# Routed experts with a token table of 224-column rows, its last 64 columns turned twice by TensorE

## Chip, cores and metric

The kernel runs on one core of a Trainium2 chip. The metric is the device time of one launch in microseconds; the median of 3 runs of the kernel before is 3833.64 us (3814.19 to 3846.70).

## The reference

A two-layer vision and text model on 16 samples: a tokenizer with a deformable convolution makes 64 image tokens per sample, 128 text tokens follow, so 16 x 192 = 3072 tokens of D = 192 columns. Each layer adds an attention and a mixture of experts to the residual stream `h`, each on a layer norm of it. The part that matters here is the first mixture of experts, in float32:

```python
glog = xf @ Wg + bg                       # 4 groups, the best 2 kept, softmax over them
elog = einsum('nd,gde->nge', xf, We) + be # 8 experts in each group, the best 4 kept
combine = gw[:, :, None] * ew             # so each token has 2 x 4 = 8 of 32 experts
for g in range(G):
    h = gelu(einsum('nd,edm->enm', xf, W1[g]) + b1[g][:, None, :])   # D = 192 -> 768
    o = einsum('enm,emd->end', h, W2[g]) + b2[g][:, None, :]         # 768 -> D
    y = y + einsum('end,ne->nd', o, combine[:, g, :])
```

The reference computes all 32 experts for all tokens; only 8 of 32 weights in `combine` are not zero for a token.

## The kernel before

The stages follow one another, each a block with its own program for every engine: setup, tokenizer, retention, gates, `slots`, `invert`, `routed` (the first mixture of experts), hyena, attention, second mixture, final norm. Only `invert` and `routed` are touched.

The routed stage computes only the chosen pairs of token and expert. The pairs are sorted by expert and cut into units of 256 slots of one expert (UNIT); there are at most 128 units (UNITS), spare slots pointing at rows of zeros. `slots` computes where each pair goes, and `invert` turns that round into a list of token numbers, `d["slots"]`. Meanwhile SP writes in `invert` the **token table** in HBM: a row per token with the normalised token (192 columns, L983), its last 64 columns once more (L984), and the token's 32 expert weights (L985); ROW is 256 + 32 = 288 columns of 4 bytes. Two DMAs write rows of zeros behind the tokens (L987). The slot list is written last (L990), since it waits for VectorE.

The loop of `routed` runs over 128 units, two per turn, and is pipelined by hand: in step s every engine works for several units, by the number `ahead` in `unit(q, v, ahead)`. The order of each engine's program sets the order of its work:

- SP loads, four units ahead, the list `source` (L1147) and the weights `wa` (the first 128 rows of W1, L1152) and `wb` (its last 64 rows, loaded into both halves of the partitions, L1154), and three ahead `b1` and `wc` (W2, L1166); for the unit behind it loads `target` (L1142).
- GpSimd (POOL) first adds the unit behind (s-1) to the sums in HBM, with two indirect accumulating DMAs (L1111), after the scatters of the unit before it have landed (L1107) and `y` is ready; then it gathers unit s+4 with two indirect DMAs of 128 table rows each (L1122) into `xq`, which has two buffers.
- TensorE does the up-projection of unit s+1 (L1192 to L1196, 6 x 5 matmuls), then the transposes of unit s+2 (L1203, four of 128 x 128, which wait for the gather), then the down-projection of unit s (L1217 and L1219, 12 pairs).
- ScalarE rounds the weights to the fast matmul format (`_hi`), applies GELU (L1245), scales the result by the token's expert weight (`share`, read from the gathered row at L1289), and rounds the transposed tile (L1286, L1287).
- VectorE subtracts the rounded parts from the full numbers (`_lo`: L1310, L1313, L1332, L1338, L1339, L1344) and finishes `y` (L1319).

Products are made in three parts, hi x hi, lo x hi and hi x lo. For the last 64 rows of W1 one array holds the hi part in its upper 64 partitions and the lo part in its lower 64 (`wb_hl`), so that one matmul does two products; for this the transposed tile `gb_hi` has the last 64 columns of the tokens in both halves of the partitions. In the kernel before they come so out of the table: the second transpose turns columns 128 to 256, which hold the 64 columns twice.

Of the kernel before, what the change touches and what calls it, by code (L numbers as in the profile page):

```python
# [21 lines left out]
P = 128  # L22
# [4 lines left out]
D = 192  # L27
D1 = D - P
# [9 lines left out]
NX0 = G0 * E0  # L38
# [830 lines left out]
UNIT = 2 * P  # L869
TILES = PAIRS * 3  # L870
KEPT = 8
ROW = 2 * P + NX0

UNITS = (TILES * P * KEPT - NX0) // UNIT + NX0
UNITS += UNITS % 2
# [86 lines left out]
def invert(k, d, combine, place):  # L962


    nc = k.nc
    S = {n: k.sem("in_" + n) for n in ("counted", "made", "marked", "summed", "chain", "x", "rows")}
    COLS = 2 * UNITS
    with ExitStack() as ctx, nc.Block() as block:  # L968
# [9 lines left out]
        @block.sync  # L978
        def _(sp):
            bias_sync(sp)  # L980
            rows = d["table"][0:TILES * P].rearrange("(t p) d -> p t d", p=P)
            xt = k.xn[:].rearrange("p j t d -> p (j t) d")
            sp.dma_start(rows[:, :, 0:D], xt[:, :, :]).then_inc(S["rows"], 16)  # L983
            sp.dma_start(rows[:, :, D:2 * P], xt[:, :, P:D]).then_inc(S["rows"], 16)  # L984
            sp.dma_start(rows[:, :, 2 * P:ROW], combine[:, :, :]).then_inc(S["rows"], 16)  # L985
            for name, n in (("table", ROW), ("sum", D)):
                sp.dma_start(d[name][TILES * P:TILES * P + 2 * P].rearrange("(p r) d -> p (r d)", r=2),  # L987
                             k.nought[:, 0:2 * n]).then_inc(S["rows"], 16)
            sp.wait_ge(S["made"], 1)
            sp.dma_start(d["slots"], ids[:, :].bitcast(F32)).then_inc(S["rows"], 16)  # L990
            sp.wait_ge(S["rows"], 96)

        @block.gpsimd
        def _(pool):
# [41 lines left out]
def routed(k, d, expert_of):  # L1036
# [10 lines left out]
    nc = k.nc  # L1047
# [7 lines left out]
    UP_BANKS, TURN_BANK, DOWN_BANK = 3, 3, 4  # L1055

    HP, WP = MC // 2, 3
    with ExitStack() as ctx, nc.Block() as block:
# [7 lines left out]

        xq = k.sb(ctx, "ro_xq", [P, 2, 2, ROW])

# [10 lines left out]
        xt = k.xn[:].rearrange("p j t d -> p (j t) d")  # L1079
# [99 lines left out]
        def _(pe):  # L1179
            def step(q, v):  # L1180
                if u := unit(q, v, 1):
                    t, w, n = u
                    pe.wait_ge(S["wa_hi"], t + 1)
                    pe.wait_ge(S["wa_lo"], t + 1)
                    pe.wait_ge(S["wb_lo"], t + 1)
                    pe.wait_ge(S["x"], t + 1)
                    for m in range(MC):
                        ps = k.bank[(w * MC + m) % UP_BANKS][:, 0:UNIT]
                        c = slice(m * P, m * P + P)

                        wait(pe, S["act"], t * MC + (m + 1 - UP_BANKS))
                        nc.tensor.matmul(ps, wa_hi[:, w, c], ga_hi[:, :], start=True, stop=False)  # L1192
                        nc.tensor.matmul(ps, wa_hi[:, w, c], ga_lo[:, :], start=False, stop=False)  # L1193
                        nc.tensor.matmul(ps, wa_lo[:, w, c], ga_hi[:, :], start=False, stop=False)  # L1194
                        nc.tensor.matmul(ps, wb_hl[:, w, c], gb_hi[:, :], start=False, stop=False)  # L1195
                        nc.tensor.matmul(ps, wb_hl[:, w, c], gb_lo[:, :], start=False,  # L1196
                                         stop=True).then_inc(S["up"], 1)
                if u := unit(q, v, 2):
                    t, w, n = u
                    pe.wait_ge(x_in[w], n * 32 + 32)  # L1200
                    for i in range(2):
                        for c in range(2):
                            mm = nc.tensor.transpose(k.bank[TURN_BANK][:, c * UNIT + i * P:c * UNIT + i * P + P],  # L1203
                                                     xq[:, w, i, c * P:c * P + P], k.ident[:, :])
                    mm.then_inc(S["turned"], 1)
                if u := unit(q, v, 0):
                    t, w, n = u
                    pe.wait_ge(S["wc_lo"], t + 1)

                    wait(pe, S["y"], t - 1)  # L1210
                    for i in range(2):
                        ps = k.bank[DOWN_BANK + 2 * w + i]
                        for m in range(MC):
                            if i == 0 and m % 2 == 0:
                                pe.wait_ge(S["h_lo"], t * HP + (m // 2 + 1))
                            hh, hl = (a[:, w, m, i * P:i * P + P] for a in (h_hi, h_lo))
                            nc.tensor.matmul(ps[:, 0:2 * D], hh, wc_hl[:, w, m, :, :].rearrange("p a d -> p (a d)"),  # L1217
                                             start=(m == 0), stop=False)
                            mm = nc.tensor.matmul(ps[:, 0:D], hl, wc_hl[:, w, m, 0, :], start=False,  # L1219
                                                  stop=(m == MC - 1))  # L1220
                    mm.then_inc(S["down"], 1)
# [13 lines left out]
        def _(act):  # L1235
# [12 lines left out]
            def step(q, v):  # L1248
                one, two, last = unit(q, v, 1), unit(q, v, 2), unit(q, v, -1)
                if two:  # L1250
                    t, w, n = two
# [30 lines left out]
                if two:  # L1282
# [4 lines left out]
                    nc.scalar.activation(gb_hi[:, :], ps[:, UNIT:2 * UNIT], ACT.Identity).then_inc(S["x_hi"], 1)  # L1287
                    e = expert(t)
                    nc.scalar.activation(share[:, bass.ds(t * 2, 2)],  # L1289
                                         xq[:, w, :, bass.ds(e + 2 * P, 1)].rearrange("p i a -> p (i a)"),  # L1290
                                         ACT.Identity).then_inc(S["share"], 1)

            steps(act, step)
# [1093 lines left out]
```

## Time and profile before

| | |
|---|---|
| median of 3 runs | 3833.64 us (3814.19 to 3846.70) |
| profiled execution | 3843.7 us, span 3841.5 us |
| TensorE busy / weight loads | 3183.1 us (83%) / 2658.2 us (69%) |
| VectorE, ScalarE, GpSimd busy | 2018.6, 1524.6, 880.8 us |
| DMA queues, share of 16 engines over the span | 24.7% (SP's), 9.3% (GpSimd's) |
| mean granted TensorE clock | 0.778 |

All rows below come from this one profiled execution. PE is TensorE's matmul, PEld its weight load, DVE VectorE, ACT ScalarE, POOL GpSimd, SPq the queue of SyncE. "out<-in" names the tile written and the tiles read. Matmuls overlap, so the starts of successive matmuls say more of their cost than their durations do. The granted clock (PEclk) is 1.00 at 2.4 GHz and 0.50 at 1.2 GHz.

### The profile page before, as it was taken

Reading aid. Unit: us, or ns where it says so; the run is one execution under the profiler, and the core shown is the slowest. Engines: PE = TensorE matmul, PEld = TensorE weight load, DVE = VectorE, ACT = ScalarE, POOL = GpSimd, SP = SyncE. Lnnn points to the kernel's source line nnn. Section 1 sums busy time; section 2 is a strip of 40 time slices with the busy share of each in tenths; the row PEclk is TensorE's granted clock in tenths of the full one; section 3 lists DMA queues with packets and bytes.
Section 4 is the critical chain, followed back from the end, with each engine's and each line's share of the span. In section 5 each row is a group of like instructions: output and inputs, shape, how many; then the busy total and the mean of one; then the engine's idle time right before and its main releaser. Section 6 shows DMA issues by size and latency. Waiting matters only on the chain. (4 is left out here: it accounts for less than half of the span.)

```text
span 3841.5 us, 60884 instructions
## 1 busy us (share of the span) xinstructions
PE 3183.1 (83%) x18016; PEld 2658.2 (69%) x18016; DVE 2018.6 (53%) x4167; ACT 1524.6 (40%) x3117; POOL 880.8 (23%) x549
## 2 busy tenths in 40 slices
PE   5888869735689989998997679958999999759996
PEld 2444434423688888898987369946778788649996
DVE  3444451268689988999987682234222222341113
ACT  4666640000477777777775330011111111103333
POOL 0000000000387777878776000000000000000001
PEclk9888886755799999999999765566566565559998
DMA  2111004001688888899986036510000000000000
GB/s 85 39 39 39 37 12 120 0 1 43 180 210 221 218 214 223 218 233 221 228 214 164 15 63 117 104 24 1 1 1 1 1 1 1 2 26 25 16 1 27
DMA packets 241552, 324.90 MB, mean 85 GB/s; under 512 B 82969, under 2 KB 178724, under 8 KB 239238
## 3 DMA queue, kind: packets, MB, share of 16 engines
q1 hardware_dynamic: 192294, 260.49, 24.7%
q0 software_dynamic: 49152, 62.95, 9.3%
q8 instruction: 72, 1.18, 0.1%
q14 instruction: 34, 0.28, 0.0%
HBM read 277.75 MB, written 44.79 MB: 84 GB/s over the span
## 5 line engine op out<-in xcount | busy, mean ns | idle before, releaser
L1111 POOL DMA_INDIRECT sum_scratch<-ro_y,ro_target x256 | 500.5, 1955 | 163.9 <-DMA sum_scratch<-ro_y,ro_target 82.5
L1217 PE MATMUL bank<-ro_wc_hl,ro_h_hi 128*128 128x384 f32 x1536 | 469.8, 373 | 0.2 <-DVE ro_wc_hl L1344 0.2
L1122 POOL DMA_INDIRECT ro_xq<-table_scratch,ro_source x256 | 353.9, 1382 | 218.6 <-DMA ro_source<-slots_scratch 132.2
L1219 PE MATMUL bank<-ro_wc_hl,ro_h_lo 128*128 128x192 f32 x1536 | 390.5, 254 | 0.0
L1245 ACT ACTIVATE ro_hT<-bank,ro_b 128x256 f32<-128x256 f32 x768 | 351.5, 480 | 18.1 <-PE bank L1196 6.5
L1219 PEld LDWEIGHTS bank<-ro_wc_hl,ro_h_lo 128*128 128x128 f32 x1536 | 300.6, 196 | 0.0
L1217 PEld LDWEIGHTS bank<-ro_wc_hl,ro_h_hi 128*128 128x128 f32 x1536 | 295.6, 192 | 0.4 <-DVE ro_wc_hl L1344 0.4
L306 PE MATMUL bank<-tk_wt,tk_hT 128*96 128x512 f32 x512 | 260.2, 671 | 37.9 <-DVE tk_wt L427 37.7
L1332 DVE TENSOR_TENSOR ro_h_lo<-ro_hT,ro_h_hi 128x512 fp32r<-128x512 f32 x384 | 267.0, 695 | 13.2
L1192 PE MATMUL bank<-ro_ga_hi,ro_wa_hi 128*128 128x256 f32 x768 | 224.5, 292 | 35.8 <-ACT ro_hT L1245 27.1
L306 PEld LDWEIGHTS bank<-tk_wt,tk_hT 128*96 128x96 f32 x512 | 92.1, 185 | 197.7 <-issue 117.8
L1565 PE MATMUL bank<-hy_z,hy_T 96*96 (+1 forms) x768 | 195.0, 348 | 30.2 <-DMA hy_T<-filters_scratch 30.1
L1193 PE MATMUL bank<-ro_ga_lo,ro_wa_hi 128*128 128x256 f32 x768 | 215.8, 281 | 0.0
L1194 PE MATMUL bank<-ro_ga_hi,ro_wa_lo 128*128 128x256 f32 x768 | 215.6, 281 | 0.0
L1195 PE MATMUL bank<-ro_gb_hi,ro_wb_hl 128*128 128x256 f32 x768 | 215.5, 281 | 0.0
L1196 PE MATMUL bank<-ro_gb_lo,ro_wb_hl 128*128 128x256 f32 x768 | 215.4, 281 | 0.0
L2149 ACT ACTIVATE x_hT<-bank,x_b 128x384 f32<-128x384 f32 x192 | 111.7, 582 | 243.5 <-PE bank L2118 243.5
L427 DVE TENSOR_TENSOR tk_wt<-tk_hy,tk_hx 128x1024 f32<-128x1024 f32 x128 | 155.4, 1224 | 94.1 <-PE bank L306 84.8
L1281 ACT ACTIVATE ro_wc_hl<-ro_wc 128x384 fp32r<-128x384 f32 x384 | 203.5, 530 | 0.0
L2190 DVE SCALAR_TENSOR_TENSOR xn<-bank,combine,xn 128x192 f32 (+1 forms) x96 | 40.1, 418 | 301.7 <-PE bank L2128 301.7
L995 POOL IOTA in_count<- 128x256 f16 x1 | 0.3, 337 | 862.6 <-ACTq L968 862.6
L1872 PE MATMUL bank<-at_va,at_pT 128*128 128x17 f32 (+1 forms) x768 | 191.9, 331 | 1.3 <-ACT at_pT L1944 1.3
(384 smaller groups left out, 7427.1 us busy)
## 6 DMA issues: line engine op xcount, KB each, us to landing
ro_wc<-in_w SPq DMA_DIRECT2D x128, 576.0 KB
ro_wa<-in_w SPq DMA_DIRECT2D x128, 384.0 KB
ro_wb<-in_w SPq DMA_DIRECT2D x256, 192.0 KB
hy_T<-filters_scratch SPq DMA_DIRECT2D x96, 288.0 KB
tk_pos<-positions_scratch SPq DMA_DIRECT2D x16, 1024.0 KB, 4.9
filters_scratch<-hz SPq DMA_DIRECT2D x2, 3456.0 KB, 20.0
ro_xq<-table_scratch,ro_source POOLq DMA_INDIRECT x256
sum_scratch<-ro_y,ro_target POOLq DMA_INDIRECT x256
```

The costliest lines, as they stand in the source:

```text
L306: mm = nc.tensor.matmul(ps_s[n][0:CS, :], hT[:, u, i, :], wt[:, i % 2, n * 512:n * 512 + 512], start=(i == 0), stop=(i == YCH - 1))
L1111: nc.gpsimd.indirect_dma_start(out=d["sum"], out_offset=bass.IndirectOffsetOnAxis(ap=target[:, w, i:i + 1], axis=0), in_=y[:, w, i, :], in ...
L1122: nc.gpsimd.indirect_dma_start(out=xq[:, w, i, :], out_offset=None, in_=d["table"], in_offset=bass.IndirectOffsetOnAxis(ap=source[:, w, i: ...
L1192: nc.tensor.matmul(ps, wa_hi[:, w, c], ga_hi[:, :], start=True, stop=False)
L1193: nc.tensor.matmul(ps, wa_hi[:, w, c], ga_lo[:, :], start=False, stop=False)
L1194: nc.tensor.matmul(ps, wa_lo[:, w, c], ga_hi[:, :], start=False, stop=False)
L1195: nc.tensor.matmul(ps, wb_hl[:, w, c], gb_hi[:, :], start=False, stop=False)
L1196: nc.tensor.matmul(ps, wb_hl[:, w, c], gb_lo[:, :], start=False, stop=True).then_inc(S["up"], 1)
L1217: nc.tensor.matmul(ps[:, 0:2 * D], hh, wc_hl[:, w, m, :, :].rearrange("p a d -> p (a d)"), start=(m == 0), stop=False)
L1219: mm = nc.tensor.matmul(ps[:, 0:D], hl, wc_hl[:, w, m, 0, :], start=False, stop=(m == MC - 1))
L1245: nc.scalar.activation(hT[:, m, :], k.bank[(w * MC + m) % UP_BANKS][:, 0:UNIT], ACT.Gelu, bias=b1[:, w, m:m + 1]).then_inc(S["act"], 1)
L1332: nc.vector.tensor_tensor(h_lo[:, w, m, :], hT[:, m, :], h_hi[:, w, m, :].bitcast(F32), ALU.subtract).then_inc(S["h_lo"], 1)
```

## The change

The table has no second copy of the last 64 columns: ROW is 192 + 32 = 224 columns, the write of the copy is gone, and the count that SP waits for is 80 for 96. The expert weights begin at column 192. In the loop, each of the two 128-token tiles of a unit is now turned by three instructions: a transpose of its columns 0 to 128, a transpose of columns 128 to 192 into partitions 0 to 64 of the bank, and a plain matmul of the same 64 columns with the identity matrix into partitions 64 to 128.

```diff
--- before.py
+++ after.py
@@ -869,7 +869,7 @@
 UNIT = 2 * P
 TILES = PAIRS * 3
 KEPT = 8
-ROW = 2 * P + NX0
+ROW = D + NX0
 
 UNITS = (TILES * P * KEPT - NX0) // UNIT + NX0
 UNITS += UNITS % 2
@@ -981,14 +981,13 @@
             rows = d["table"][0:TILES * P].rearrange("(t p) d -> p t d", p=P)
             xt = k.xn[:].rearrange("p j t d -> p (j t) d")
             sp.dma_start(rows[:, :, 0:D], xt[:, :, :]).then_inc(S["rows"], 16)
-            sp.dma_start(rows[:, :, D:2 * P], xt[:, :, P:D]).then_inc(S["rows"], 16)
-            sp.dma_start(rows[:, :, 2 * P:ROW], combine[:, :, :]).then_inc(S["rows"], 16)
+            sp.dma_start(rows[:, :, D:ROW], combine[:, :, :]).then_inc(S["rows"], 16)
             for name, n in (("table", ROW), ("sum", D)):
                 sp.dma_start(d[name][TILES * P:TILES * P + 2 * P].rearrange("(p r) d -> p (r d)", r=2),
                              k.nought[:, 0:2 * n]).then_inc(S["rows"], 16)
             sp.wait_ge(S["made"], 1)
             sp.dma_start(d["slots"], ids[:, :].bitcast(F32)).then_inc(S["rows"], 16)
-            sp.wait_ge(S["rows"], 96)
+            sp.wait_ge(S["rows"], 80)
 
         @block.gpsimd
         def _(pool):
@@ -1199,9 +1198,11 @@
                     t, w, n = u
                     pe.wait_ge(x_in[w], n * 32 + 32)
                     for i in range(2):
-                        for c in range(2):
-                            mm = nc.tensor.transpose(k.bank[TURN_BANK][:, c * UNIT + i * P:c * UNIT + i * P + P],
-                                                     xq[:, w, i, c * P:c * P + P], k.ident[:, :])
+                        nc.tensor.transpose(k.bank[TURN_BANK][:, i * P:i * P + P], xq[:, w, i, 0:P], k.ident[:, :])
+                        nc.tensor.transpose(k.bank[TURN_BANK][0:D1, UNIT + i * P:UNIT + i * P + P], xq[:, w, i, P:D],
+                                            k.ident[:, :])
+                        mm = nc.tensor.matmul(k.bank[TURN_BANK][D1:P, UNIT + i * P:UNIT + i * P + P], xq[:, w, i, P:D],
+                                              k.ident[:, :], start=True, stop=True)
                     mm.then_inc(S["turned"], 1)
                 if u := unit(q, v, 0):
                     t, w, n = u
@@ -1287,7 +1288,7 @@
                     nc.scalar.activation(gb_hi[:, :], ps[:, UNIT:2 * UNIT], ACT.Identity).then_inc(S["x_hi"], 1)
                     e = expert(t)
                     nc.scalar.activation(share[:, bass.ds(t * 2, 2)],
-                                         xq[:, w, :, bass.ds(e + 2 * P, 1)].rearrange("p i a -> p (i a)"),
+                                         xq[:, w, :, bass.ds(e + D, 1)].rearrange("p i a -> p (i a)"),
                                          ACT.Identity).then_inc(S["share"], 1)
 
             steps(act, step)
```

## Rows read from the trace of the kernel before

**Rows 1.** One line's instructions: count, duration ns min/median/max, first and last start (us).
```profile
L1203 PE MATMUL bank<-ident,ro_xq x512: 270/272/476, 1000.2 to 2077.8; 128*128 128x128 f32 x171
```

**Rows 2.** Stretches: us, busy us (count) of PE, PEld, DVE, ACT, POOL; PEclk, DMA share, GB/s.
```profile
1000.00:2090.00 1090.00, 990.45 (x7409) 966.81 (x7410) 991.73 (x1660) 832.02 (x2045) 842.59 (x503) 0.98 0.88 218
...
1505.00:1545.00 40.00, 38.41 (x294) 37.29 (x293) 39.16 (x66) 33.73 (x82) 30.28 (x20) 1.00 0.93 232
```

**Rows 3.** TensorE's waits, 1000 to 2090: us in total, times, longest us.
```profile
PE bank L1203 <- DMA ro_xq<-table_scratch,ro_source: 83.9, 48, 21.0
PE bank L1192 <- ACT ro_hT L1245: 27.1, 27, 1.7
```

**Rows 4.** GpSimd's waits in the same stretch.
```profile
POOL sum_scratch L1111 <- DMA sum_scratch<-ro_y,ro_target: 79.7, 48, 3.1
...
POOL sum_scratch L1111 <- DVE ro_y L1319: 0.3, 1, 0.3
```

**Rows 5.** The page's costliest groups: busy us, mean ns, idle before and releaser.
```profile
L1111 POOL DMA_INDIRECT sum_scratch<-ro_y,ro_target x256 | 500.5, 1955 | 163.9 <-DMA sum_scratch<-ro_y,ro_target 82.5
...
L1122 POOL DMA_INDIRECT ro_xq<-table_scratch,ro_source x256 | 353.9, 1382 | 218.6 <-DMA ro_source<-slots_scratch 132.2
```

**Rows 6.** Timeline: start us, us, instruction, idle before; GpSimd and VectorE.
```profile
1405.00 3.17 POOL L1122 DMA_INDIRECT ro_xq<-table_scratch,ro_source  x1 [0.30 <-issue]
...
1405.11 1.34 DVE L1344 TENSOR_TENSOR ro_wc_hl<-ro_wc,ro_wc_hl 128x1152 fp32r<-128x1152 f32 x1
...
1541.36 0.98 POOL L1122 DMA_INDIRECT ro_xq<-table_scratch,ro_source  x1 [0.30 <-issue]
```

**Rows 7.** Timeline of TensorE, one unit of the loop.
```profile
1702.49 0.30 PE L1192 MATMUL bank<-ro_ga_hi,ro_wa_hi 128*128 128x256 f32 x1
...
1705.93 0.28 PE L1196 MATMUL bank<-ro_gb_lo,ro_wb_hl 128*128 128x256 f32 x1
1706.27 0.66 PE L1203 MATMUL bank<-ident,ro_xq 128*128 128x128 f32 x4
1706.68 0.42 PE L1217 MATMUL bank<-ro_wc_hl,ro_h_hi 128*128 128x384 f32 x1
...
1710.16 0.30 PE L1192 MATMUL bank<-ro_ga_hi,ro_wa_hi 128*128 128x256 f32 x1
```

**Rows 8.** Timeline of SP's DMA issues while the table is written.
```profile
865.95 5.02 SPq L984 DMA_DIRECT2D table_scratch<-xn  x1
...
981.82 0.34 SPq L990 DMA_DIRECT2D slots_scratch<-in_ids  x1
```

**Rows 9.** DMA queues, 1000 to 2080 us: packets, MB, share of 16 engines.
```profile
q1 hardware_dynamic: 111118, 175.06, 56.6%
q0 software_dynamic: 47873, 61.85, 32.3%
```

**Rows 10.** Timeline of TensorE in the hyena stage, where 64-wide weights follow transposes.
```profile
2186.02 0.81 PE L1440 MATMUL bank<-xT,hy_w 65*128 65x384 f32 x2
2186.66 0.60 PE L1450 MATMUL bank<-ident,hy_zc 128*96 128x128 f32 x4
2187.20 0.86 PE L1439 MATMUL bank<-xT,hy_w 128*64 128x384 f32 x2
2187.89 0.81 PE L1440 MATMUL bank<-xT,hy_w 65*64 65x384 f32 x2
2188.63 0.64 PE L1450 MATMUL bank<-ident,hy_zc 128*96 128x128 f32 x4
```

**Rows 11.** Timeline of TensorE after the loop; the row left out is L1231's.
```profile
2112.87 0.42 PE L1230 MATMUL bank<-ident,xn 128*128 128x128 f32 x1
...
2113.30 0.42 PE L1230 MATMUL bank<-ident,xn 128*128 128x128 f32 x1
```

**Rows 12.** The stretch of rows 11, columns as in rows 2.
```profile
2112.30:2113.90 1.60, 1.51 (x6) 1.01 (x6) 0.04 (x1) 0.00 (x0) 0.00 (x0) 0.50 1.08 349
```

**Rows 13.** Groups by line and shape: busy us, mean ns, idle before and releaser.
```profile
L1831 PE MATMUL bank<-at_kT,at_qT 16*64 16x192 f32 x384 | 51.6, 511 | 3.1 <-DVE at_mx L1983 2.6
```

## The prediction

> **What bounds the kernel now.** The page's busy shares are means over stages, so I first cut out the stages that the change touches: the writing of the token table, and the routed loop. In the loop the first tile is transposed at 1000.2 us and the last at 2077.8 us [rows 1], 128 units with 127 steps between them, so 8.49 us a unit. There TensorE is busy 990 of 1090 us, VectorE 992, GpSimd 843, and the DMA engines have a mean share of 0.88 [rows 2]. Four resources stand close together, so the waits decide.
>
> TensorE waits 83.9 us for gathered tiles, of which one wait of 21.0 us is the start of the loop; that leaves 62.9 us in 47 units. It waits 27.1 us for ScalarE's GELU [rows 3]. So the gather is late in about a third of the units. Why? GpSimd waited 79.7 us, in 48 units, for its own earlier scatter-add to land (L1107), and 0.3 us in all for the y that it scatters [rows 4]. It is not fed too late; it runs as a chain of its own: two scatters of 1955 ns and two gathers of 1382 ns [rows 5] are 6.67 us, with 0.30 us ahead of each [rows 6] 7.87 us, and 79.7/128 = 0.62 us of landing make 8.5 us. That is the unit. GpSimd with its landings is what I take as the bound of the average unit.
>
> It has two paces. Around 1405 us the second gather instruction takes 3.17 us, while VectorE runs its long subtraction L1344; around 1541 us the same instruction takes 0.98 us [rows 6]. In that quick stretch (1505 to 1545) GpSimd issues 20 instructions, four a unit, so 5 units in 40 us, 8.0 us each, and VectorE is busy 39.2 of the 40 us [rows 2]: VectorE holds the pace of the quick units, GpSimd that of the slow ones.
>
> TensorE alone would be faster than both. From one first up-matmul to the next are 1710.16 - 1702.49 = 7.67 us; in it the four transposes start 0.34 us after the last up-matmul, where 0.12 us is the step of the 30 before it (3.44 us over 29 steps) [rows 7], so its own work is 7.45 us, about 1.0 us under the mean unit and 0.55 us under a quick one.
>
> **The change, part by part.**
>
> 1. One table write less (L984), and a narrower row in the others. The removed write is issued at 865.95 us and takes 5.02 us of SP's queue; the loop's first gather also needs the slot list, which is issued at 981.82 us [rows 8]. More than 100 us lie between, so this is worth nothing. SP's later issues there move up by 5 us into idle time. Without that cover it would give 5 us.
>
> 2. Rows of 896 bytes for 1152. Per unit 256 rows lose 256 bytes each, over the loop 8.39 MB. No gather of the new width is in the trace, so I bound its saving by the two queues of the loop (1080 us): the weight queue moved 175.06 MB in 56.6% of the engines' time, 0.286 MB/us, the GpSimd queue 61.85 MB in 32.3%, 0.177 MB/us [rows 9]. So 29 to 47 us of the DMA engines' time, 0.23 to 0.37 us a unit. It is on the path only where a landing is. Lowest: nothing, as GpSimd's own time doesn't follow bytes (the 768-byte scatter takes longer than the 1152-byte gather [rows 5]) and the number of rows stays. Highest: every unit is shortened by 0.37, so -47 us. I take the 48 waits for a landing [rows 4] at 0.23 us each, -11 us: the weight queue's rate, because a gather is plain reads, while the other rate holds the accumulating scatters.
>
> 3. Two more TensorE instructions per unit. Before, four transposes take 1706.68 - 1706.27 = 0.41 us [rows 7]. After, two of the four have 64 columns of weights, and each of these is followed by a plain matmul over 128 columns. Two plain fp32 matmuls of 384 columns take 0.64 us (2186.02 to 2186.66 [rows 10]), so 128 columns take 0.11 us. Lowest: 2 x 0.11 = 0.22 us a unit, 28 us over the loop (less only in rival C). But the new matmul is 64 columns wide and no transpose. The nearest rows are in the next stage: two pairs of 64-wide plain matmuls between transposes. The first pair begins 0.54 us after four transposes began, where 4 x 0.11 = 0.44 is expected: +0.10. It lasts 0.69 us where the 128-wide pair lasts 0.64: +0.05. From the second pair to the next transpose are 0.74 us for 0.64: +0.10 [rows 10]. So an excursion to 64-wide plain matmuls costs about 0.25 us beside its own work. A 64-wide *transpose* (L1231) costs none: with one between them, two 128-wide transposes start 0.43 us apart [rows 11], two bare steps of 128 columns at the granted clock of 0.50 there [rows 12], 1.2 GHz. The new order (transpose 128, transpose 64, matmul 64, twice) has two excursions, so 2 x (0.11 + 0.25) = 0.72 us a unit, 92 us. I take this end, since the form is the same.
>
> The Trainium skill, TensorEngine Tiling, Key Properties, has a rule that speaks against the change: switching the tiling mode, not merely the tile, drains the engine. By it the term stands at its 92 us end; without it, at 28.
>
> How much of the 0.72 is on the path? TensorE's own work goes from 7.45 to 8.17 us. Units that wait for a gather pay nothing, as the next tile comes when GpSimd has issued it. For the other 80 units, a quick one of 8.0 us becomes 8.17: 80 x 0.17 = +14 us. Lowest 0; highest +92 with nothing hidden, or +29 if only the 62.9 us of gather waits hide it. The scatters are not delayed: y comes early, as the 0.3 us of waiting shows [rows 4].
>
> 4. ScalarE's L1290 reads another column of the tile, the same instruction: nothing. The lower half of gb_hi gets the same numbers as before, and VectorE's subtractions are unchanged.
>
> Sum: -11 + 14 = +3 us. The profiled execution took 3843.7 us, its span 3841.5 with 2.2 us around it, and is 10.1 us above the median of 3833.64. So I forecast 3837 us for the median.
>
> **The rivals.**
>
> A. TensorE becomes the bound (slower). Place: between the last up-matmul and the first down-matmul of each unit. For it: 0.72 us a unit against 0.49 us of gather waits (62.9/128) and 0.21 us for GELU (27.1/128) leaves no idle time on average, and the waits are uneven. Against: 8.17 is still under 8.49. It decides from the point where TensorE's own work and the waits that stay pass 8.5 us. Price +29 to +92, so 3863 to 3926, middle 3894. Chance 0.20.
>
> B. The DMA engines are the limit behind the landings (share 0.88 [rows 2]). Then the whole 29 to 47 us come off, and TensorE's part hides behind the rest: 3787 to 3805, about 3796. For it: 79.7 us of waits for landings. Against: in the slow stretch it is issue time, not landing, that holds GpSimd. Chance 0.12.
>
> C. The new matmul costs nothing, because it and the 64-wide transpose before it lie on two column halves of the array. For it: the attention's 64-wide matmuls of 16 rows overlap, 384 of a mean of 511 ns in 51.6 us [rows 13], 134 ns each. Against: a 64-wide transpose keeps the full step of a 128-wide one [rows 11], so it is not run as half an array. Then only the -11 stays: 3823. Chance 0.06. The Trainium skill, TensorEngine Tiling, Key Properties, says that different tiles load weights and multiply in parallel; by it C would hold, and the overlapping rows agree for tiles of rows.
>
> D. The change shortens nothing that GpSimd waits for, and the extra TensorE time is hidden: 3834, inside the forecast and counted with it, 0.62 together.
>
> **Numbers.** The likeliest case gives 3837, its own bounds are 3823 and 3863. The range reaches to the middle of B and into the middle of A: 3800 to 3880; it leaves out about 0.08 below and 0.10 above. One per cent, 38 us, is about what a measurement of this kernel, whose runs lie between 3814 and 3847, tells from no change. Faster, under 3795: half of B and a little of C, 0.07. Slower, over 3872: two thirds of A, and an upper edge of the forecast in which VectorE's long subtraction meets the second gather in more units, 0.19. Within: 0.74.
>
> **What would show it.** Step 1: the slot list is still issued last, over 90 us after the table. Step 2: the GpSimd queue's bytes fall from 61.85 to about 53.5 MB and its share by 2 to 4 points; GpSimd's wait for landings falls from 79.7 to about 69 us; gathers stay near 1382 ns. Step 3: from the first transpose to the first down-matmul 0.41 us becomes 1.1; 0.63 would mean no drain, 0.41 rival C. TensorE's waits for gathers shrink as its own time fills them, and the unit stays between 8.4 and 8.6 us. I am wrong if the waits for gathers stay and TensorE's part is added to them (A), or if units take 8.2 us (B).

## The result and the profile after

The changed kernel takes 3882.04 us (median of 4 runs, 3863.79 to 3887.44) where the kernel before takes 3832.06 (4 runs beside it); the ratio is 1.0124, with a 95% interval of 1.0070 to 1.0179. The change makes the kernel slower by about 1.2%. All ratios here leave out executions that are over 1.5% longer than the fastest of the same kernel, and are not the quotients of the medians, which are of all executions (here 1.0130). The median is 45 us above the forecast of 3837 and 2 us above the upper end of the range, and it lies on the side that was given a chance of 0.19. The profiled execution took 3883.32 us, its span is 3881.1 us.

First the loop's length, from the first transpose of the 128 units to the last (columns as in [rows 1]):

```profile
L1201 PE MATMUL bank<-ident,ro_xq x256: 269/328/476, 988.2 to 2097.5; 128*128 128x128 f32 x128
```

That is 1109.3 us for 127 steps, 8.73 us a unit, where [rows 1] gave 8.49. Next the busy time of the loop's stretch, columns as in [rows 2]:

```profile
1000.00:2090.00 1090.00, 1064.99 (x7727) 964.34 (x7728) 978.10 (x1623) 832.21 (x1998) 846.22 (x495) 1.00 0.83 206
```

TensorE is busy 1065 of 1090 us, where it was 990; VectorE is down from 992 to 978 and the DMA share from 0.88 to 0.83. One engine has moved to the edge; none of the others has. The waits of TensorE in the same stretch say it too:

```profile
PE bank L1201 <- DMA ro_xq<-table_scratch,ro_source: 23.2, 29, 2.2
PE bank L1191 <- ACT ro_wa_hi L1256: 1.7, 1, 1.7
```

The waits for gathered tiles fell from 62.9 us (83.9 less the start, [rows 3]) to 23.2, and the wait for GELU (27.1 us before) is gone: the row at L1191, the up-matmul, is now one of 1.7 us for a rounded weight. What fills that time is seen in one unit of TensorE's timeline, to be read by its starts as [rows 7]:

```profile
1704.99 0.33 PE L1201 MATMUL bank<-ident,ro_xq 128*128 128x128 f32 x1
1705.16 0.27 PE L1202 MATMUL bank<-ident,ro_xq 128*64 128x128 f32 x1
1705.36 0.43 PE L1204 MATMUL bank<-ident,ro_xq 128*64 128x128 f32 x2
1705.73 0.33 PE L1201 MATMUL bank<-ident,ro_xq 128*128 128x128 f32 x1
...
1706.46 0.44 PE L1218 MATMUL bank<-ro_wc_hl,ro_h_hi 128*128 128x384 f32 x1
```

From the first transpose to the first down-matmul (L1218) are 1706.46 - 1704.99 = 1.47 us, where [rows 7] had 0.41: 1.06 us more per unit, where the prediction said 0.72. In both units TensorE had waited for the tile. On a tile that was ready the same way takes 1.40 us:

```profile
1696.23 0.27 PE L1201 MATMUL bank<-ident,ro_xq 128*128 128x128 f32 x1
...
1697.63 0.44 PE L1218 MATMUL bank<-ro_wc_hl,ro_h_hi 128*128 128x384 f32 x1
```

Each plain matmul (L1204) stands in the unit above as "x2". The line's own rows say what that is:

```profile
L1204 PEld LDWEIGHTS bank<-ident,ro_xq x512: 132/135/231, 988.8 to 2097.9; 128*64 128x64 f32 x171
L1204 PE MATMUL bank<-ident,ro_xq x512: 272/322/477, 988.8 to 2098.0; 128*64 128x128 f32 x171
```

The program issues 256 such matmuls (two a unit) and the trace has 512 weight loads and 512 matmuls: **a plain fp32 matmul is executed as two**, where an fp32 transpose is one. The page's totals agree: 18528 matmuls of TensorE stand against 18016 in both profiles of the kernel before, 512 more, four a unit and not two.

```profile
span 3881.1 us, 61907 instructions
...
PE 3298.2 (85%) x18528; PEld 2691.6 (69%) x18528; DVE 2027.5 (52%) x4167; ACT 1546.8 (40%) x3117; POOL 900.1 (23%) x549
```

The Trainium skill, FP8 and Floating Point Precision, TensorE Precision Notes, states that true fp32 takes four passes through the array. This trace agrees in that a plain matmul is more than one pass: two loads and two matmuls, 0.22 us together where a transpose takes a step of 0.11. What share of the passes each record holds, no run here shows.

The rest of the 1.06 us stands where the engine turns from transposes to plain matmuls and back. These are the weight loads that start late without waiting for another engine (columns: us in total, times, longest us):

```profile
PEld bank L1204 <- issue: 49.3, 250, 0.2
...
PEld bank L1201 <- issue: 21.4, 125, 0.2
PEld bank L1218 <- issue: 20.6, 120, 0.2
```

At L1204 that is the two entries into a plain matmul of each unit, at L1201 and L1218 the two ways out, some 0.2 us each. The kernel before has no such wait at its transposes or at its first down-matmuls, though it too goes from transposes to plain matmuls there. What costs is the plain matmul with 64 columns of weights. In the hyena stage of the kernel before, one with 128 columns starts 0.44 us after the first of four transposes, which is their four steps and nothing more, where one with 64 columns starts after 0.54 us [rows 10]:

```profile
2184.93 0.60 PE L1450 MATMUL bank<-ident,hy_zc 128*96 128x128 f32 x4
2185.37 0.81 PE L1439 MATMUL bank<-xT,hy_w 128*128 128x384 f32 x2
```

GpSimd, the engine that the prediction took for the bound, now waits longer for its scatters to land (columns as in [rows 4]), its scatters are as long as before and its gathers 6% longer, 1470 ns for 1382 [rows 5]:

```profile
POOL sum_scratch L1110 <- DMA sum_scratch<-ro_y,ro_target: 99.2, 53, 3.1
...
POOL sum_scratch L1110 <- DVE ro_y L1320: 0.6, 2, 0.3
```

```profile
L1110 POOL DMA_INDIRECT sum_scratch<-ro_y,ro_target x256 | 497.4, 1943 | 177.3 <-DMA sum_scratch<-ro_y,ro_target 107.3
...
L1121 POOL DMA_INDIRECT ro_xq<-table_scratch,ro_source x256 | 376.4, 1470 | 216.3 <-DMA ro_source<-slots_scratch 126.8
```

Its wait for landings is 99.2 us for 79.7 before, and y holds it for 0.6 us. That it runs at TensorE's pace these rows do not show; the kernel with ten more transposes (e8_pad10, below) does. The queues, columns as in [rows 9]:

```profile
q1 hardware_dynamic: 108531, 170.56, 54.1%
q0 software_dynamic: 46746, 52.10, 28.8%
```

The GpSimd queue moved 52.10 MB for 61.85 and took 28.8% for 32.3%, as the narrower rows should (2.4% of its packets are missing because the slower loop does fewer units in the same 1080 us), without any of it showing in the time.

### The profile page after: what moved, and what is told of

Same layout as the page of the kernel before. It is cut to its first block and busy times, and to the rows that moved or that the text cites. A ratio compares the mean times of both kernels' runs of the same rounds, so it can differ in the third digit from the quotient of the medians.

```text
span 3881.1 us, 61907 instructions
## 1 busy us (share of the span) xinstructions
PE 3298.2 (85%) x18528; PEld 2691.6 (69%) x18528; DVE 2027.5 (52%) x4167; ACT 1546.8 (40%) x3117; POOL 900.1 (23%) x549
## 5 line engine op out<-in xcount | busy, mean ns | idle before, releaser
L1218 PE MATMUL bank<-ro_wc_hl,ro_h_hi 128*128 128x384 f32 x1536 | 458.5, 367 | 0.2 <-DVE ro_wc_hl L1345 0.2
L1121 POOL DMA_INDIRECT ro_xq<-table_scratch,ro_source x256 | 376.4, 1470 | 216.3 <-DMA ro_source<-slots_scratch 126.8
L1218 PEld LDWEIGHTS bank<-ro_wc_hl,ro_h_hi 128*128 128x128 f32 x1536 | 288.3, 188 | 22.0 <-issue 20.8
L1191 PE MATMUL bank<-ro_ga_hi,ro_wa_hi 128*128 128x256 f32 x768 | 219.1, 285 | 3.4 <-ACT ro_wa_hi L1256 1.7
L1331 DVE CAST ro_h_hi<-ro_hT 128x512 fp32r<-128x512 f32 x384 | 171.1, 446 | 65.9 <-ACT ro_hT L1246 58.3
```

Source lines behind the costliest of these rows:

```text
L1121: nc.gpsimd.indirect_dma_start(out=xq[:, w, i, :], out_offset=None, in_=d["table"], in_offset=bass.IndirectOffsetOnAxis(ap=source[:, w, i: ...
```

## The experiments

Four theories stand behind the expectations of the first four kernels. **T**: TensorE's time per unit is what makes the changed kernel slower, whatever the width of the rows. **N**: the narrower rows cost something at the gather. **G**: the narrower rows gain some 0.2 us a unit, so that the change loses more on TensorE than the time shows. **P**: the new order shifts the phase of VectorE against GpSimd, so that the long gathers of [rows 6] come more often. The routed stage in them runs from the first to the last instruction of the stage's lines; in the profile of the kernel before it is 983.9 to 2151.7 us, 1167.8 us. Each kernel was timed beside the kernel before on the same chip.

**The three instructions with the wide table** (e1_wide_three): the kernel before, with only TensorE's part of the change. In the edits "..." stands for what is cut.

```diff
-  for c in range(2):
-      mm = nc.tensor.transpose(bank[:, c*UNIT + ...], xq[:, w, i, c*P:c*P + P], ident)
+  nc.tensor.transpose(bank[:, ...], xq[:, w, i, 0:P], ident)
+  nc.tensor.transpose(bank[0:D1, UNIT + ...], xq[:, w, i, P:D], ident)
+  mm = nc.tensor.matmul(bank[D1:P, UNIT + ...], xq[:, w, i, P:D], ident, start=True, stop=True)
```

> The table of before (rows of 288, doubled columns) with the three TensorE instructions of the changed kernel. Theory T (TensorE's own time per unit, 0.41 to 1.47 us between first transpose and first down-matmul, is the whole loss): unit 8.7 to 8.8 us, first transpose to first down-matmul 1.47 us, ratio to before 1.010 to 1.016. Rival N (the narrow rows cost, through slower gathers on GpSimd): ratio 1.00, unit 8.5. Rival G (narrow rows gain about 0.2 us a unit, which hid part of TensorE's cost): ratio 1.015 to 1.022, unit 8.9.

3876.82 us, ratio 1.0066 (1.0029 to 1.0102). The loop, and its stretch as in [rows 2]:

```profile
L1202 PE MATMUL bank<-ident,ro_xq x256: 270/328/476, 999.7 to 2109.4; 128*128 128x128 f32 x128
```

```profile
1000.00:2090.00 1090.00, 1065.77 (x7687) 966.06 (x7686) 970.79 (x1614) 830.50 (x1990) 830.91 (x492) 0.99 0.86 214
```

The loop is 1109.7 us, 8.74 us a unit, and TensorE is busy 1066 us of the stretch: the changed kernel within 0.01 us a unit, with the old table. So TensorE's part alone makes the longer loop, and the narrower rows neither add to it (N) nor give any of it back (G). The whole time says less: the ratio is under the 1.010 to 1.016 that T expected, and its interval and the change's share only 1.0070 to 1.0102.

**Three transposes** (e2_three_turns): the changed kernel, in which the plain matmul is replaced by a transpose of columns 64 to 192 over all 128 partitions, whose lower half the 64-wide transpose then overwrites.

```diff
-  nc.tensor.transpose(bank[0:D1, UNIT + ...], xq[:, w, i, P:D], ident)
-  mm = nc.tensor.matmul(bank[D1:P, UNIT + ...], xq[:, w, i, P:D], ident, start=True, stop=True)
+  nc.tensor.transpose(bank[:, UNIT + ...], xq[:, w, i, D1:D], ident)
+  mm = nc.tensor.transpose(bank[0:D1, UNIT + ...], xq[:, w, i, P:D], ident)
```

> The narrow table, but the second copy of the 64 columns comes from transposes alone: per tile a transpose of columns 0 to 128, one of columns 64 to 192 (its lower half is the wanted copy), and a 64-wide transpose over its upper half. No plain matmul. Theory T: 0.63 us from first transpose to first down-matmul (six steps of 0.11), unit 8.4 to 8.5, ratio 0.995 to 1.002. Rival N: the loss stays, ratio 1.008 to 1.015. Rival G: ratio 0.990 to 0.996, unit 8.25 to 8.4.

3855.10 us, ratio 1.0024 (0.9991 to 1.0057). Loop, then one unit on TensorE:

```profile
L1201 PE MATMUL bank<-ident,ro_xq x256: 270/273/473, 989.3 to 2065.7; 128*128 128x128 f32 x128
```

```profile
1707.30 0.33 PE L1201 MATMUL bank<-ident,ro_xq 128*128 128x128 f32 x1 [1.69 <-DMA ro_xq<-table_scratch,ro_source]
1707.46 0.27 PE L1202 MATMUL bank<-ident,ro_xq 128*128 128x128 f32 x1
...
1707.93 0.42 PE L1218 MATMUL bank<-ro_wc_hl,ro_h_hi 128*128 128x384 f32 x1
```

Six transposes take 1707.93 - 1707.30 = 0.63 us, the 0.41 of [rows 7] and two more steps of 0.11. The loop is 1076.4 us, 8.48 a unit, as before the change. It has as many calls on TensorE as the changed kernel; only the plain matmul is gone, and with it the loss in the loop. The ratio is just over the 1.002 that T expected at most, with no change inside its interval.

**One excursion for two** (e3_one_excursion): the changed kernel, with all four transposes of a unit ahead of its two plain matmuls.

```diff
   for i in range(2):
       nc.tensor.transpose(bank[:, ...], xq[:, w, i, 0:P], ident)
       nc.tensor.transpose(bank[0:D1, UNIT + ...], xq[:, w, i, P:D], ident)
+  for i in range(2):
       mm = nc.tensor.matmul(bank[D1:P, UNIT + ...], xq[:, w, i, P:D], ident, start=True, stop=True)
```

> The changed kernel with its six instructions in another order: four transposes, then the two 64-wide plain matmuls together, so one excursion in place of two. Theory T with a price per excursion: first transpose to first down-matmul falls from 1.47 to about 1.2 us (one excursion of 0.25 to 0.30 saved), unit 8.73 to about 8.5 to 8.6, ratio 1.005 to 1.009. If the price sat in the plain matmuls themselves (two instructions each): 1.47 us stays, ratio 1.012. Rival N: 1.012.

3855.17 us, ratio 1.0019 (0.9987 to 1.0051). Loop, then one unit:

```profile
L1201 PE MATMUL bank<-ident,ro_xq x256: 270/272/477, 988.3 to 2076.0; 128*128 128x128 f32 x128
```

```profile
1701.04 0.27 PE L1201 MATMUL bank<-ident,ro_xq 128*128 128x128 f32 x1
1701.15 0.27 PE L1202 MATMUL bank<-ident,ro_xq 128*64 128x128 f32 x1
1701.26 0.27 PE L1201 MATMUL bank<-ident,ro_xq 128*128 128x128 f32 x1
1701.37 0.27 PE L1202 MATMUL bank<-ident,ro_xq 128*64 128x128 f32 x1
1701.57 0.65 PE L1205 MATMUL bank<-ident,ro_xq 128*64 128x128 f32 x4
1702.15 0.44 PE L1219 MATMUL bank<-ro_wc_hl,ro_h_hi 128*128 128x384 f32 x1
```

The way to the first down-matmul is 1702.15 - 1701.04 = 1.11 us on a tile that was ready; on such tiles it is 0.35 us with the four transposes alone (below) and 1.40 us in the changed kernel. So this order costs 0.76 us a unit: four plain records of 0.108 us, 0.43, and 0.33 for one excursion. The changed kernel costs 1.05: the same 0.43, and 0.62 for two. Both give **0.31 to 0.33 us per excursion**, so the price goes by the switches and not by the matmuls. The Trainium skill, TensorEngine Tiling (Array Packing), Key Properties, states that changing the tiling mode, and not just the tile, drains the engine. The prediction weighed that rule, and these two runs agree with it, at the 0.31 to 0.33 us a time. The loop is 1087.7 us, 8.56 a unit, as T expected; the ratio, expected at 1.005 to 1.009, shows no loss at all. So 0.3 us less on TensorE gives most of the loss back, and more of it than T said.

**ScalarE writes both halves** (e4_act_copy): the changed kernel with two transposes per tile (128 and 64 columns); ScalarE reads the 64 rows twice and writes them into either half of gb_hi.

```diff
-  nc.tensor.matmul(bank[D1:P, UNIT + ...], xq[:, w, i, P:D], ident, start=True, stop=True)
...
-  nc.scalar.activation(gb_hi[:, :], ps[:, UNIT:2*UNIT], Identity)
+  nc.scalar.activation(gb_hi[0:D1, :], ps[0:D1, UNIT:2*UNIT], Identity)
+  nc.scalar.activation(gb_hi[D1:P, :], ps[0:D1, UNIT:2*UNIT], Identity)
```

> The narrow table with two transposes per tile (128 and 64 wide) and no third instruction; ScalarE writes the rounded 64 columns twice, once into each half of gb_hi, reading the same 64 partitions. TensorE as before (0.41 to 0.45 us), ScalarE 0.25 to 0.4 us a unit more, with some 24% idle. Theory T: unit 8.3 to 8.5, ratio 0.992 to 1.002. Rival N: ratio 1.008 to 1.015. If ScalarE has no slack at this place: unit 8.7, ratio 1.007.

3830.73 us, ratio 0.9941 (0.9907 to 0.9974). The loop:

```profile
L1201 PE MATMUL bank<-ident,ro_xq x256: 270/272/476, 990.9 to 2071.7; 128*128 128x128 f32 x128
```

1080.8 us, 8.51 a unit: the loop of before, though the whole time is 21 us shorter than that of the kernel before (3851.61 us). The gain is not in the loop of this profile; the next run asks where it is.

**The same kernel again** (e5_act_copy_again), with more executions and a second profile; no edit beside that of e4_act_copy. Theory O in the expectation: stages that the change does not touch differ from execution to execution.

> The kernel with narrow rows, two transposes per 128-row half and ScalarE writing the 64 columns into both halves, timed again with a second profile. TensorE's own time per unit is that of the kernel before (start of the transposes to the first down-matmul 0.36 us), so theory T (TensorE's time sets the loop) expects the unit of before, 8.48 us, and a routed stage within 5 us of 1167.8 us. Its first timing gave a ratio of 0.994 although its first profile shows the routed stage at 1170.8 us: if the gain lies in stages that the change doesn't touch (theory O, the granted clock of retention and attention differing from execution to execution), the ratio now moves towards 1.000 (0.996 to 1.002) and the retention stage can come out at 175 us as in before. If narrow rows gain something real outside the loop, the ratio stays at 0.991 to 0.996 and retention stays at 162 to 167 us. Theory G (narrow rows gain 0.2 us per unit) expects a unit of 8.3 us.

3832.53 us, ratio 0.9976 (0.9944 to 1.0007). The loop:

```profile
L1201 PE MATMUL bank<-ident,ro_xq x256: 270/273/475, 997.4 to 2060.4; 128*128 128x128 f32 x128
```

1063.0 us, 8.37 a unit. The gain shrank to 0.24%, with no change inside the interval, as O expected. The loop of one and the same kernel differs by 18 us between two executions; T's 8.48 us a unit, and its stage within 5 us of 1167.8, were missed by as much (the stage took 1152.7). Retention, from 574.6 to 746.6 us, takes 172.0 us, so narrow rows do not hold it at 162 to 167.

**Narrow rows alone** (e6_narrow_alone): the changed kernel with two 128-wide transposes per tile, the second of columns 64 to 192. It leaves out the copy of the last 64 columns in partitions 0 to 64 of the bank, which then hold columns 64 to 128; its result is wrong by that, its instructions are as many as before.

```diff
-  nc.tensor.transpose(bank[0:D1, UNIT + ...], xq[:, w, i, P:D], ident)
-  mm = nc.tensor.matmul(bank[D1:P, UNIT + ...], xq[:, w, i, P:D], ident, start=True, stop=True)
+  mm = nc.tensor.transpose(bank[:, UNIT + ...], xq[:, w, i, D1:D], ident)
```

> Narrow rows with nothing added: TensorE makes two 128-wide transposes per half as before, the second over columns 64 to 192, so that the lower half of that operand holds other columns than it should (that part of the result is left wrong); instructions of TensorE, ScalarE and VectorE are as many and as long as before. T and 'narrow rows are worth nothing in the loop' expect a unit of 8.45 to 8.51 us and a routed stage of 1163 to 1172 us. G expects a unit near 8.3 us and a stage near 1145 us. N (shorter rows cost something at the gather) expects 8.6 us or more.

3836.64 us, ratio 0.9986 (0.9959 to 1.0013), so -5 us, give or take 10 (its median is 2 us above the 3834.69 beside it, so not even the sign is sure). Loop, TensorE's transposes and first down-matmul, GpSimd's queue (1000 to 2080 us) and its wait for landings:

```profile
L1201 PE MATMUL bank<-ident,ro_xq x256: 270/273/474, 1003.3 to 2053.5; 128*128 128x128 f32 x128
```

```profile
1705.06 0.27 PE L1201 MATMUL bank<-ident,ro_xq 128*128 128x128 f32 x1
...
1705.41 0.42 PE L1216 MATMUL bank<-ro_wc_hl,ro_h_hi 128*128 128x384 f32 x1
```

```profile
q0 software_dynamic: 48988, 54.45, 30.8%
```

```profile
POOL sum_scratch L1110 <- DMA sum_scratch<-ro_y,ro_target: 61.6, 36, 2.7
```

The loop is 1050.2 us, 8.27 a unit, the shortest seen. Beside the first profile of before that would be G, and T's 8.45 to 8.51 us is missed. The control below shows what it is worth.

**The kernel before once more** (e7_before_again); no edit.

> The kernel before itself, as a control: ratio 1.000 within 0.003. Its second profile says how far stages repeat. Theory O expects the routed stage to repeat within 3 us of 1167.8 us but retention (175 us in two profiles with wide rows, 162 to 167 us in four with narrow rows) and attention (749 us) to differ by 5 to 20 us; if the narrow rows act on retention, it shows 175 us again.

3830.05 us, ratio 1.0002 (0.9971 to 1.0034). The same rows:

```profile
L1203 PE MATMUL bank<-ident,ro_xq x512: 270/273/472, 988.5 to 2047.4; 128*128 128x128 f32 x171
```

```profile
q0 software_dynamic: 48864, 62.06, 32.6%
```

```profile
POOL sum_scratch L1111 <- DMA sum_scratch<-ro_y,ro_target: 66.0, 39, 2.8
```

The loop of the unchanged kernel is 1058.9 us, 8.34 a unit, where [rows 1] had 1077.6: 18.7 us from execution to execution, where O expected the stage to repeat within 3 us, and its wait for landings is 66.0 us where [rows 4] had 79.7. Against this profile the narrow rows alone shorten the loop by 8.7 us, well inside that spread, and the waits by 4.4. What they do save is the DMA engines' time: 30.8% of 1080 us for 32.6%, 19 us. Outside the loop the unchanged kernel differs as well. Here is a stretch of retention, first in the profile of before, then in this one (columns as in [rows 2]):

```profile
580.00:730.00 150.00, 140.92 (x376) 73.41 (x376) 16.91 (x50) 11.28 (x28) 0.00 (x0) 0.63 0.25 70
```

```profile
580.00:730.00 150.00, 140.72 (x436) 74.65 (x436) 19.61 (x58) 12.89 (x32) 0.00 (x0) 0.75 0.24 68
```

The granted clock is 0.63 in the one and 0.75 in the other, in code that no version touches; the second profile also has retention at 162 us. So the expectation that retention follows the width of the rows falls, and so does any reading of two single profiles stage by stage.

**Ten more transposes** (e8_pad10): the kernel before, with TensorE's time raised by transposes alone.

```diff
-  for c in range(2):
+  for c in [0] * 5 + [0, 1]:
```

> The kernel before with ten more 128-wide transposes per unit (columns 0 to 128 again, into the same place), which need about 10 x 0.108 = 1.08 us of TensorE and no plain matmul, so about the 1.05 us that the change adds between the first transpose and the first down-matmul (0.36 to 1.41 us). T: it is TensorE's time alone, so the unit is 8.70 to 8.76 us, the routed stage 1195 to 1200 us, and the ratio 1.005 to 1.010. S (what hurts in the changed kernel is the change to a plain matmul and back, beyond the time that it takes on TensorE): the unit stays at 8.5 us or less and the ratio at 1.000 to 1.003.

3881.28 us, ratio 1.0103 (1.0067 to 1.0139). Loop, one unit and the stretch:

```profile
L1203 PE MATMUL bank<-ident,ro_xq x1792: 270/273/476, 999.1 to 2115.8; 128*128 128x128 f32 x200
```

```profile
1702.42 1.69 PE L1203 MATMUL bank<-ident,ro_xq 128*128 128x128 f32 x14
1703.87 0.42 PE L1217 MATMUL bank<-ro_wc_hl,ro_h_hi 128*128 128x384 f32 x1
```

```profile
1000.00:2090.00 1090.00, 1060.55 (x8397) 1051.25 (x8396) 966.01 (x1606) 826.24 (x1981) 851.28 (x489) 1.00 0.87 213
```

1.45 us to the first down-matmul, 1.10 over the 0.35; a loop of 1116.7 us, 8.79 a unit; TensorE busy 1061 us. The same dose of TensorE's time, without one plain matmul and with the old table, gives the loss of the change; the unit is even 0.03 us over what T expected. T holds and S falls: it matters that the time is spent on TensorE, not on what.

**Six more transposes** (e9_pad6): the same edit with `[0] * 3 + [0, 1]`.

> The kernel before with six more 128-wide transposes per unit, some 6 x 0.108 = 0.65 us of TensorE, so that its own work is 7.45 + 0.65 = 8.10 us: about what the prediction put for the changed kernel (8.17 us). T with a knee: the unit stays inside or near the spread that the kernel before shows by itself (8.33 and 8.48 us in its two profiles, routed stage 1149 to 1168 us), at most 8.56 us, and the ratio is 1.000 to 1.005, so that the first 0.7 us per unit are nearly free and only what lies above them is paid. T without a knee (every us on TensorE is paid in part from the first on): the unit is 8.6 to 8.7 us and the ratio 1.006 or more.

3844.98 us, ratio 0.9989 (0.9941 to 1.0036). Loop and one unit (the profiled execution took 3875.18 us, 30 us over the median, so its loop may be one of the longer ones):

```profile
L1203 PE MATMUL bank<-ident,ro_xq x1280: 270/273/475, 992.0 to 2080.6; 128*128 128x128 f32 x183
```

```profile
1700.23 1.25 PE L1203 MATMUL bank<-ident,ro_xq 128*128 128x128 f32 x10
1701.24 0.42 PE L1217 MATMUL bank<-ro_wc_hl,ro_h_hi 128*128 128x384 f32 x1
```

1.01 us to the first down-matmul, 0.66 more than 0.35, and a loop of 1088.6 us, 8.57 a unit. That misses the 8.56 expected at most by 0.01 us, and the whole time shows no loss at all. There is a knee, though not a sharp one: were each us on TensorE paid alike, the 1.0103 for 1.10 us would make 1.0062 of 0.66 us, above this interval.

**The changed kernel again** (e10_after_again); no edit.

> The changed kernel itself, timed beside the kernel before with more runs and with a second profile. T: TensorE is busy nearly all the time, so the loop repeats, with a unit of 8.70 to 8.78 us and a routed stage of 1195 to 1202 us, while retention can come out at 162 or 175 us; the ratio is 1.007 to 1.013. If the first profile's 8.73 us was a chance of that execution, the unit can fall to 8.5 to 8.6 us and the ratio to 1.004 or less.

3883.56 us beside 3841.16, ratio 1.0129 (1.0053 to 1.0204). The loop:

```profile
L1201 PE MATMUL bank<-ident,ro_xq x256: 270/328/477, 996.8 to 2110.7; 128*128 128x128 f32 x128
```

1113.9 us, 8.77 a unit. A loop that TensorE holds repeats well (8.73, 8.77, and 8.74 with the wide table), one that it does not hold spreads (8.34 and 8.49).

All kernels, in the order of what they add to TensorE's time per unit (on a tile that is ready):

| kernel | added, us | rows | routed stage, us | loop, us | us a unit | ratio to before |
|---|---|---|---|---|---|---|
| before, two profiles | 0 | wide | 1167.8, 1148.8 | 1077.6, 1058.9 | 8.49, 8.34 | 1.0002 (0.9971 to 1.0034) |
| narrow alone | 0 | narrow | 1140.6 | 1050.2 | 8.27 | 0.9986 (0.9959 to 1.0013) |
| ScalarE writes both, two timings | 0 | narrow | 1170.8, 1152.7 | 1080.8, 1063.0 | 8.51, 8.37 | 0.9941 (0.9907 to 0.9974), 0.9976 (0.9944 to 1.0007) |
| three transposes | 0.22 | narrow | 1166.2 | 1076.4 | 8.48 | 1.0024 (0.9991 to 1.0057) |
| six more transposes | 0.66 | wide | 1178.9 | 1088.6 | 8.57 | 0.9989 (0.9941 to 1.0036) |
| one excursion | 0.76 | narrow | 1176.6 | 1087.7 | 8.56 | 1.0019 (0.9987 to 1.0051) |
| three instructions | 1.05 | wide | 1197.2 | 1109.7 | 8.74 | 1.0066 (1.0029 to 1.0102) |
| the change, two timings | 1.05 | narrow | 1198.2, 1202.9 | 1109.3, 1113.9 | 8.73, 8.77 | 1.0124 (1.0070 to 1.0179), 1.0129 (1.0053 to 1.0204) |
| ten more transposes | 1.10 | wide | 1205.1 | 1116.7 | 8.79 | 1.0103 (1.0067 to 1.0139) |

The time goes by the second column and not by the third. Up to 0.76 us the whole time shows no loss; from there to 1.05 us it rises by 0.7 to 1.3%. The single units of the traces show why. Of the 127 steps from one unit's first transpose to the next, 66 took under 8.4 us in the first profile of before, the shortest tenth about TensorE's own 7.45; with six more transposes 76 and with one excursion 79 still do. In both profiles of the change, with the three instructions on the wide table and with ten more transposes it is one of 127. There TensorE's own work has become the least that a unit takes.

## Why the prediction went wrong, step by step

**The step that failed is step 3, and in it one term: the price of the plain matmul.** The sum had 2 x (0.11 + 0.25) = 0.72 us a unit. Measured are 2 x (0.22 + 0.31) = 1.06. Of the 0.34 us that are missing, 0.22 are the second record of each plain matmul, and 0.12 are excursions of 0.31 for 0.25. The first was to be seen before: the rows of the hyena stage [rows 10] show each call of L1439 or L1440 as "x2" while the four transposes of L1450 stand as "x4". I took the two records for two matmuls; the code has one call there, and the count of a line's records against the calls in the code would have told it.

**The size of step 3's second half held; its picture did not.** It said that TensorE's own work rises to 8.17 us and that this hides but for some 14 us, and that it would decide from about 8.5 us of own work and remaining waits. Two kernels put it there: one excursion (7.45 + 0.76 = 8.21) and six more transposes (7.45 + 0.66 = 8.11) have ratios of 1.0019 and 0.9989. By the step's own sum, 80 units beyond 8.0 us, the first (narrow rows) would take 17 us more, less the 11 of step 2, and the second 9 us more: 1.0015 and 1.0023, both inside the intervals. But the quick unit of 8.0 us came from one stretch of 40 us: in the profile it was read from, 29 of 127 units take under 7.6 us, near TensorE's own time, so they had far more than 0.17 us to pay. That the total fits all the same is in part luck; how the rest of it is hidden is open. With the right price own work is 7.45 + 1.06 = 8.51 us, no longer under the 8.34 to 8.49 us of the two profiles of before, and with the 23.2 us of waits that stayed, 0.18 a unit, it comes to 8.69 of the 8.73 measured. The 0.3 us between 8.2 and 8.5 made the difference between no change and 1.2%.

**Rival A is what happened,** at its place, between the last up-matmul and the first down-matmul, by its mechanism and past its point of 8.5 us. Its price was 29 to 92 us. The mean loop of the two profiles of the changed kernel is 1111.6 us, that of the two profiles of before 1068.3: +43 us, where the medians differ by 50 and by 42 us. So the loss fits into the loop, though the single pair of profiles has only 32 us of its 40 there: stages that no version touches differ as well, attention with 749.3 us in the first profile of before, 772.8 in the first of the change and 749.1 in its second. A got 0.20 because I weighed it at 0.72 us a unit. That its price held is in part luck: by its own sum the right 1.06 us, 136 us over the loop, less the 62.9 us of gather waits would have been at least 73 us, and more was hidden than that.

**Step 2: the bytes fell, the term did not come.** The queue's bytes went to 52.10 MB (narrow alone: 54.45), about the 53.5 said, its share down by 3.5 and 1.8 points (part of the 3.5 is the slower loop), and gathers took 1470 ns where near 1382 was said; with narrow rows alone they take 1351, in the second profile of before 1332, so their length does not go by the rows' width. But the saving in the DMA engines' time is 19 us with narrow rows alone, 0.15 us a unit, under the lower end of 0.23. And the wait for landings, said to fall to 69 us, is 99.2 in the changed kernel and 61.6 with narrow rows alone; the unchanged kernel has 79.7 and 66.0. That wait is what is left over from the pace of the others, so 48 waits times a saving was no sound way to price it. Whether the -11 us exist is open: the ratio of narrow rows alone, -5 us, give or take 10, fits with them and with nothing. A gain of 0.2 us a unit (26 us) lies outside two of the three intervals of narrow rows with nothing added on TensorE, but inside that of the first timing of the kernel in which ScalarE writes both halves (10 to 36 us); the 38 us in the middle of B lie outside all three.

**Steps 1 and 4** went as said: the slot list is issued last, over 100 us after the table's writes, and ScalarE and VectorE do the same work. C is excluded: the way to the first down-matmul grew by 1.06 us and not by nothing.

**The reading of the bound** missed something that one profile could not show: the unit of 8.49 us that GpSimd's chain summed to was one execution's; the next had 8.34. And the sum cannot tell the bound. For the changed kernel the same sum, 2 x 1.943 + 2 x 1.470 + 4 x 0.30 + 99.2/128, gives 8.80 us, again about the unit, although TensorE sets the pace there: an engine's work and waits together make up the unit whoever holds it. The steps that reach TensorE's own 7.45 us said more. P was not needed for any of these times and was not tested by itself.

A kernel that does the same work without the excursion is the one in which ScalarE writes both halves: narrow rows, ratios of 0.9941 and 0.9976, so by the ratios 1.5 to 1.8% better than the change (1.0129/0.9976 and 1.0124/0.9941). By its two timings it leads the kernel before by 0.6 and 0.2%, and the second cannot be told from none.

## What to carry to other kernels

Count a line's records in the trace against its calls in the code before a duration from it becomes a price: here a plain fp32 matmul is two records where a transpose is one. When an engine has 1 us of slack in a loop of 8.5, put the whole addition on it, switches included, beside the slack, and look at what is left with the upper price and not with the middle one. Profile the kernel before twice: a difference of two single profiles under the spread of the unchanged kernel, 19 us in this loop, says nothing of a change.

## What the runs showed of the hardware beyond what was expected

- A plain fp32 matmul with 64 columns of weights and 128 moving columns runs as two weight loads and two matmuls, 0.22 us; an fp32 transpose of the same tile as one, 0.11 us, whether it fills 64 or 128 partitions.
- One excursion from transposes to plain 64-wide matmuls and back costs 0.31 to 0.33 us, with two records in it or with four. A plain fp32 matmul with 128 columns of weights costs nothing of the kind after transposes (0.44 us from the first of four, where one with 64 columns starts after 0.54).
- The granted clock of unchanged code differs from execution to execution of one kernel (0.63 and 0.75 in the same stretch of retention), and a loop that several engines share varied by 1.8% where one that TensorE holds varied by 0.4%.
